# Forward transform as four 128x128 matrices, and ctx times wo one step earlier, in a cross-attention and mixture-of-experts kernel

## The chip, the cores and the metric

The kernel runs on one core of one Trainium2 chip. The metric is the device time of one execution in microseconds. TensorE multiplies matrices, VectorE (DVE) and ScalarE (ACT) work on tiles and can read TensorE's result banks (PSUM), GpSimd (POOL) works on tiles in SBUF and issues indirect transfers, and SyncE (SP) issues most of the plain transfers.

## The reference, cut to what matters

`x` and `ctx` are 4 batches of 512 tokens by 256 features, in float32. The first block is an attention by correlation:

```
xn = layernorm(x);  Q = xn @ wq;  K = ctx @ wk;  V = ctx @ wv      # 16 heads of 16 features
corr = irfft(rfft(Q over the 512 tokens) * conj(rfft(K)))          # per head and feature
top_vals, top_idx = top_k(corr, 6);  w = softmax(top_vals)
out[t] = sum_i w[i] * V[(t - top_idx[i]) % 16]                     # t is the feature within a head
x = x + out @ wo
```

The second block is a mixture of 4 experts, two per token:

```
logits = layernorm(x) @ wr + br;  the two best experts and their softmax gates
h = gelu(xhat @ w1[e] + b1[e]);  y = h @ w2[e] + b2[e];  x = x + sum gates * (y - c_sel + c_sum)
c = gelu(b1) @ w2 + b2                                             # what an expert gives for a zero input
```

## The kernel before, in words

The attention part runs over the batches b = 0 to 3, in a software pipeline written out by hand; each engine has its own list of steps, and semaphores join them. For each batch:

- `fold_x(b)`, `fold_ctx_early(b)` (VectorE, b = 0 and 2 for ctx) and `fold_ctx(b)` (GpSimd, b = 1 and 3) fold the 512 tokens, which lie as four blocks of 128: differences of blocks 0,1 and 2,3, their sums, and of these sums again sum and difference. `front(b)` on TensorE (L1194) multiplies the folded tiles by cosines and sines and fills one bank for each half of the features of ctx and of x; `from_bank` on ScalarE copies each bank to `spectra`. Two banks take turns.
- `project(b)` (TensorE, L1209) multiplies the spectra by wk and wq. `copy_k(b)` (ScalarE) copies the K half, `products(b)` (VectorE) multiplies the spectra, `cross_spectrum(b)` (GpSimd) joins the products, `inverse(b)` (TensorE, L1235) transforms back into the banks INV and INV+1.
- `evens_copy(b)` (ScalarE) and `top_lags(b)` (VectorE, L779) form the correlation, its six best lags and the matrix `mix` (`exp_top(b)` on ScalarE in between).
- `ctx_wo(b)` (TensorE, L1247) multiplies ctx by wo into the same INV banks, once the correlation is read; `copy_ctx_wo(b)` (ScalarE) copies it. `value_wo(b)` multiplies by wv, with the transposes of `mix` between its two halves; `attend(b)` applies the transposed mix. `add_att(b)` (VectorE, L815) adds the residual and takes the statistics for the second layernorm.
- `rsqrt` (GpSimd) and `norm_x1(b)` (ScalarE) normalise, `transpose_xhat(b)`, `copy_xhat(b)` and `logits(b)` give the router's logits, `choose(b)` (VectorE), `prefix(b)` (TensorE) and `route(b)` (VectorE) the row of each token, and `scatter(b)` (GpSimd, L412) writes the rows by expert with eight indirect transfers.

TensorE's order in step b is: project(b+1), transpose_xhat(b-1), ctx_wo(b), logits(b-1), value_wo(b), prefix(b-1), attend(b), half of inverse(b+1), front(b+2), the other half. In step 3 `unmoved` (products of gelu(b1) with w2) stands in place of the projection.

Beside this, w2 is split into a high and a low part in 16 stages: ScalarE issues the load of the next stage and rounds this one (`split_w2`, L512), VectorE subtracts (L763). Four stages belong to each step, at fixed places in both lists.

SP's queue takes x(b) and ctx(b) in turn with the outputs of the first block. Behind the third step it waits for the scatters of batches 0 and 1, loads the first two tiles of 256 rows, then b2 (`row_shift`), in this order. `row_shift_first` (VectorE, L1072) waits for b2, and `route(2)` stands behind it; the third column of the first tile's matmuls (`up(0)`) waits for `route(2)`'s first result (`s_rank`). The expert part then runs over tiles of 256 rows.

Of the kernel before, what the change touches and what calls it, by code (L numbers as in the profile page):

```python
# [43 lines left out]
for _name, _n in [("F_AA", P), ("F_AB", P), ("F_B", 2 * D), ("G_RE", D), ("G_IE", D), ("G_RO", D), ("G_IO", D),  # L44
                  ("IDENT", P), ("BLOCK", P), ("TRI", P), ("ONES", P), ("IOTA16", DH), ("LAG0", 1), ("NOTDC", 1),
                  ("EXPERT", E), ("REGION", NI * E), ("TOKEN", B * NI), ("TILE", NT)]:
    COLS[_name] = (_at, _at + _n)
    _at += _n
# [9 lines left out]
def xattn_ffn_kernel(nc, x, ctx_in, wq, wk, wv, wo, w1, b1, w2, b2, wr, br, consts, out):  # L58
    with ExitStack() as stack:
# [157 lines left out]

        s_cst, s_wqk, s_wvo, s_wr, s_b1, s_b2, s_w1 = [sem(n) for n in
# [62 lines left out]
        def _(sp):  # L281
            def load_x(b):
                if b >= 2:
                    sp.wait_ge(s_fx, b - 1)
                sp.dma_start(xn[:, b % 2, :, :], x[b].rearrange("(i p) d -> p i d", p=P)).then_inc(s_xin[b % 2], 16)
# [7 lines left out]
            def load_ctx(b):  # L293
# [3 lines left out]
                sp.dma_start(cs[:, b % 2, :, :], ctx_in[b].rearrange("(i p) d -> p i d", p=P)).then_inc(s_cin[b % 2], 16)  # L297
# [16 lines left out]
            load_residual(1)  # L314
            sp.wait_ge(s_blank, 2)
# [50 lines left out]
        def _(pool):  # L366
# [19 lines left out]
            def fold_ctx(b):  # L386
# [4 lines left out]
                step(nc.gpsimd.tensor_tensor(fct[:, :, :], c[:, 0:2, :], c[:, 2:4, :], ALU.add))  # L391
                nc.gpsimd.tensor_tensor(fc[:, 2:4, :], c[:, 0:2, :], c[:, 2:4, :], ALU.subtract)
                nc.gpsimd.tensor_tensor(fc[:, 0, :], fct[:, 0, :], fct[:, 1, :], ALU.add)
                step(nc.gpsimd.tensor_tensor(fc[:, 1, :], fct[:, 0, :], fct[:, 1, :], ALU.subtract))
# [33 lines left out]
            fold_ctx(1)  # L428
# [56 lines left out]
        def _(act):  # L485
# [70 lines left out]
            def copy_mix(b):  # L556
                act.wait_ge(s_mt, b + 1)
                nc_act(mixt[:, :, :], ps[:, INV, 0:D], ACT.Copy).then_inc(s_mtc, 1)
# [82 lines left out]
            nc_act(b1t[:, :, :], ps[:, INV + 1, 0:E * HC], ACT.Copy).then_inc(s_b1t, 1)  # L641
            evens_copy(0)
            exp_top(0)
            for b in range(B):
# [20 lines left out]
                if b < B - 1:  # L665
                    copy_ctx_wo(b)
                split_w2(4 * b + 1)
# [3 lines left out]
                if b + 2 < B:  # L671
                    norm_x(b + 2)
# [45 lines left out]
        def _(dve):  # L718
# [17 lines left out]

            def fold_ctx_early(b):
# [5 lines left out]
                c = cs[:, b % 2, :, :]  # L743
                step(v.tensor_tensor(fc[:, 2:4, :], c[:, 0:2, :], c[:, 2:4, :], ALU.subtract))
                step(v.tensor_tensor(corr[:, :, 0:D], c[:, 0:2, :], c[:, 2:4, :], ALU.add))
                v.tensor_tensor(fc[:, 0, :], corr[:, 0, 0:D], corr[:, 1, 0:D], ALU.add)
                v.tensor_tensor(fc[:, 1, :], corr[:, 0, 0:D], corr[:, 1, 0:D], ALU.subtract).then_inc(s_fc, 1)
# [5 lines left out]
            def fold_x(b):  # L753
# [3 lines left out]
                a = xn[:, b % 2, :, :]  # L757
# [763 lines left out]
```

## Time and profile before

| | us |
|---|---|
| median of 3 runs | 364.92 (364.73 to 365.32) |
| the profiled execution | 365.66 |
| its span | 363.6 |
| TensorE busy in the span | 343.1 (94%) |
| VectorE busy | 252.2 (69%) |
| ScalarE busy | 217.3 (60%) |
| GpSimd busy | 169.0 (46%) |

Times of the trace count from the span's start. The difference of 2.1 us between the execution and its span lies outside what the trace covers. The attention part lies in about the first 130 us, the expert part in the rest. A matmul in float32 is recorded as two passes, so "x8" may be four products; the matmuls are pipelined, so what a group takes of TensorE's time is the distance from its start to the start of the next group.

### The profile page before, as it was taken

Reading aid. Unit: us, or ns where it says so; the run is one execution under the profiler, and the core shown is the slowest. Engines: PE = TensorE matmul, PEld = TensorE weight load, DVE = VectorE, ACT = ScalarE, POOL = GpSimd, SP = SyncE. Lnnn points to the kernel's source line nnn. Section 1 sums busy time; section 2 is a strip of 40 time slices with the busy share of each in tenths; the row PEclk is TensorE's granted clock in tenths of the full one; section 3 lists DMA queues with packets and bytes.
Section 4 is the critical chain, followed back from the end, with each engine's and each line's share of the span. In section 5 each row is a group of like instructions: output and inputs, shape, how many; then the busy total and the mean of one; then the engine's idle time right before and its main releaser. Section 6 shows DMA issues by size and latency. Waiting matters only on the chain.

```text
span 363.6 us, 8196 instructions
## 1 busy us (share of the span) xinstructions
PE 343.1 (94%) x2463; PEld 319.5 (88%) x2464; DVE 252.2 (69%) x657; ACT 217.3 (60%) x438; POOL 169.0 (46%) x216
## 2 busy tenths in 40 slices
PE   7899999999989989999989999999999999999970
PEld 7798778778869689999988999999999999999960
DVE  4565788869799868979966665666656665567850
ACT  1432557456425557999387678667866686655450
POOL 3490611655817327178665424532454235424751
PEclk9999999999999999999999999999999999999996
DMA  8963354443523463173253233312331233112210
GB/s 279 387 202 108 102 188 163 130 131 153 183 86 111 136 194 105 47 206 61 47 119 60 16 58 58 48 16 50 58 53 16 42 44 41 30 17 31 29 14 0
DMA packets 25820, 34.70 MB, mean 95 GB/s; under 512 B 2976, under 2 KB 22336, under 8 KB 25792
## 3 DMA queue, kind: packets, MB, share of 16 engines
q0 software_dynamic: 7664, 12.67, 17.3%
q1 hardware_dynamic: 13776, 17.48, 15.2%
q10 hardware_dynamic: 4352, 4.20, 3.9%
q8 instruction: 14, 0.23, 0.3%
q14 instruction: 14, 0.11, 0.1%
HBM read 22.17 MB, written 12.56 MB: 96 GB/s over the span
## 4 chain that ended last, share of the span: by engine, by line
PE 76%; DMA 6%; DVE 5%; POOL 4%; issue 4%; ACT 1%; SPq 1%; DVEq 0%; ACTq 0%; POOLq 0%
PE banks L1421 8%; PE banks L1402 8%; PE banks L1420 8%; PE banks L1422 8%; PE banks L1403 8%; PE banks L1404 8%; PE banks L1230 8%; PE banks L1205 3%; PE banks L1253 3%; PE banks L1378 2%; PE banks L1399 2%; PE banks L1400 2%; DMA row_shift<-in_L_ffn_b 2%; POOL rows_by_expert L418 1%; DMA ctx_ring<-in_ctx 1%
## 5 line engine op out<-in xcount | busy, mean ns | idle before, releaser
L1420 PE MATMUL banks<-w2hi,hidden_hi 128*128 x280 | 78.9, 282 | 0.5 <-DVE hidden_lo L992 0.3
L1421 PE MATMUL banks<-w2lo,hidden_hi 128*128 x280 | 79.1, 283 | 0.0
L1422 PE MATMUL banks<-w2hi,hidden_lo 128*128 x280 | 79.1, 282 | 0.0
L1402 PE MATMUL banks<-xhat_hi,w1hi 128*128 128x256 f32 x256 | 73.8, 288 | 2.2 <-DVE rank L858 1.3
L992 DVE TENSOR_TENSOR hidden_lo<-hidden,hidden_hi 128x512 fp32r<-128x512 f32 (+1 forms) x76 | 48.6, 653 | 39.0 <-ACT hidden_hi L610 39.0
L1403 PE MATMUL banks<-xhat_lo,w1hi 128*128 128x256 f32 x256 | 72.4, 283 | 0.0
L1404 PE MATMUL banks<-xhat_hi,w1lo 128*128 128x256 f32 x256 | 72.4, 283 | 0.0
L455 POOL TENSOR_TENSOR y_gated<-y_shifted,gates_tile 128x256 f32<-128x256 f32 x35 | 31.9, 911 | 78.6 <-DVE y_shifted L1014 76.5
L464 POOL DMA_INDIRECT out<-y_gated,tokens_tile x35 | 57.4, 1641 | 15.7 <-issue 15.7
L623 ACT ACTIVATE hidden<-banks,b_tile 128x256 f32<-128x256 f32 x128 | 53.3, 467 | 17.1 <-PE banks L1404 16.7
L1420 PEld LDWEIGHTS banks<-w2hi,hidden_hi 128*128 128x128 f32 x280 | 53.2, 190 | 1.0 <-issue 1.0
L1422 PEld LDWEIGHTS banks<-w2hi,hidden_lo 128*128 128x128 f32 x280 | 52.6, 188 | 0.0
L1421 PEld LDWEIGHTS banks<-w2lo,hidden_hi 128*128 128x128 f32 x280 | 52.4, 187 | 0.0
L1402 PEld LDWEIGHTS banks<-xhat_hi,w1hi 128*128 128x128 f32 x256 | 49.0, 191 | 2.9 <-DVE rank L858 1.5
L1403 PEld LDWEIGHTS banks<-xhat_lo,w1hi 128*128 128x128 f32 x256 | 49.1, 192 | 0.0
L1404 PEld LDWEIGHTS banks<-xhat_hi,w1lo 128*128 128x128 f32 x256 | 49.0, 192 | 0.0
L1005 DVE TENSOR_TENSOR w1lo<-w1raw,w1hi 128x1024 fp32r<-128x1024 f32 x38 | 46.0, 1252 | 4.1 <-issue 3.5
L610 ACT ACTIVATE hidden_hi<-hidden 128x512 fp32r<-128x512 f32 (+1 forms) x76 | 45.5, 598 | 3.6
L418 POOL DMA_INDIRECT rows_by_expert<-rows_ring,positions x32 | 34.8, 1089 | 22.8 <-DVE rows_ring L877 13.0
L591 ACT ACTIVATE w1hi<-w1raw 128x1024 fp32r x38 | 38.2, 1052 | 7.3 <-issue 4.9
L600 ACT ACTIVATE xhat_hi<-banks 128x512 fp32r<-128x512 f32 (+1 forms) x19 | 10.6, 560 | 27.8 <-PE banks L1378 27.8
L499 ACT ACTIVATE spectra<-banks 128x512 f32<-128x512 f32 x16 | 9.6, 598 | 22.8 <-PE banks L1205 22.8
(218 smaller groups left out, 646.1 us busy)
## 6 DMA issues: line engine op xcount, KB each, us to landing
rows_in<-rows_by_expert SPq DMA_DIRECT2D x16, 261.0 KB, 3.7
w1raw<-in_L_ffn_w POOLq DMA_DIRECT2D x4, 1024.0 KB, 6.6
w_stage<-in_L_ffn_w ACTq DMA_DIRECT2D x16, 256.0 KB, 3.0
x_ring<-in_x SPq DMA_DIRECT2D x4, 512.0 KB, 5.4
ctx_ring<-in_ctx SPq DMA_DIRECT2D x4, 512.0 KB, 4.7
residual_ring<-in_x SPq DMA_DIRECT2D x4, 512.0 KB, 7.9
out<-residual_ring SPq DMA_DIRECT2D x4, 512.0 KB, 2.6
rows_by_expert<-blank_row SPq DMA_DIRECT2D x6, 261.0 KB, 4.7
```

What stands on the lines that cost most here:

```text
L418: pool.indirect_dma_start(out=rows[:, :], out_offset=bass.IndirectOffsetOnAxis(ap=pos[:, b, k, i:i + 1], axis=0), in_=pay[:, r, i, :], in_ ...
L464: pool.indirect_dma_start(out=out_rows, out_offset=bass.IndirectOffsetOnAxis(ap=idt[:, r, s, :], axis=0), in_=yg[:, r, s, :], in_offset=No ...
L610: nc_act(hhi[:, r, two, 0:n], hs[:, two, 0:n], ACT.Copy).then_inc(s_hhi, 1)
L623: nc_act(dst, src, ACT.Gelu, bias=b1c[:, r, h:h + 1]).then_inc(s_gelu, 1)
L992: v.tensor_tensor(hlo[:, r, two, 0:n], hs[:, two, 0:n], hhi[:, r, two, 0:n].bitcast(F32), ALU.subtract).then_inc(s_hlo, 1)
L1005: v.tensor_tensor(w1lo[:, r, c, :], w1raw[:, bass.ds(e, 1), c, :].rearrange("p a h -> p (a h)"), w1hi[:, r, c, :].bitcast(F32), ALU.subtra ...
L1402: mm(dst, w1hi[:, r, c, w], xhi[:, r, c, :], start=(c == 0), stop=False)
L1403: mm(dst, w1hi[:, r, c, w], xlo[:, r, c, :], start=False, stop=False)
L1404: last = mm(dst, w1lo[:, r, c, w], xhi[:, r, c, :], start=False, stop=(c == DC - 1))
L1420: mm(dst, hh, whi, start=(h == 0), stop=False)
L1421: mm(dst, hh, wlo, start=False, stop=False)
L1422: last = mm(dst, hl, whi, start=False, stop=(h == HC - 1))
```

## The change

The tokens 128 to 255 and 384 to 511 of each batch of x and ctx are laid out in reverse order on the host (and wo likewise), so that the folds pair t with L/2 - 1 - t, half a step off the grid. The spectrum then comes from four products of 128x128 for each bank, each with a folded part of its own, where before there were two of 128 and two of 256 columns. The first part of the constants shrinks from 768 to 512 columns. The fold has four operations on 512 elements of VectorE (two on 512 and two on 256 before); on GpSimd it has six.

Further: `ctx_wo(0)` comes ahead of `inverse(0)`, and `ctx_wo(b+1)` ahead of `attend(b)`; the copy of it on ScalarE moves with it, and the second w2 split of each step stands behind it. `value_wo(b)` is split into its halves, the first ahead of `logits(b-1)`. The ctx of batch 1 is folded on VectorE in place of GpSimd; GpSimd folds ctx of batch 3 in step 0 already. The statistics, rsqrt and normalisation of x of batches 2 and 3, and the loads of x and ctx, are earlier in their lists.

```diff
-                        quarters = bank[:, 0:2 * P].rearrange("p (r h n) -> p r h n", r=2, h=2)
-                        mm(quarters[:, :, 0, :], f[:, 0, w], const("F_AA"), start=True, stop=True)
-                        mm(quarters[:, :, 1, :], f[:, 1, w], const("F_AB"), start=True, stop=True)
-                        for k in range(2):
-                            last = mm(bank[:, 2 * P:4 * P], f[:, 2 + k, w],
-                                      const("F_B")[:, k * D:(k + 1) * D], start=(k == 0), stop=(k == 1))
+                        for k, (part, matrix) in enumerate(SPECTRUM):
+                            last = mm(bank[:, k * P:(k + 1) * P], f[:, part, w], const(matrix), start=True, stop=True)
```

VectorE's fold, for x and for ctx of batches 0, 1 and 2, and the start of its list:

```diff
+            folding = corr[:, :, :].rearrange("p c (i d) -> p (c i) d", i=2)
+            def fold(dst, a, done, n):
+                v.tensor_tensor(folding[:, 0:2, :], a[:, 0:2, :], a[:, 2:4, :], ALU.add)
+                step(v.tensor_tensor(folding[:, 2:4, :], a[:, 0:2, :], a[:, 2:4, :], ALU.subtract))
+                v.tensor_tensor(dst[:, SUM_EVEN:SUM_ODD + 1, :], folding[:, 0:4:2, :], folding[:, 1:4:2, :], ALU.add)
+                v.tensor_tensor(dst[:, DIF_EVEN:DIF_ODD + 1, :], folding[:, 0:4:2, :], folding[:, 1:4:2, :],
+                                ALU.subtract).then_inc(done, 1)
+                dve.wait_ge(done, n)
...
             stats_x(1)
+            fold_ctx_early(1)
+            products(0, (0,))
             fold_x(1)
-            products(0)
+            products(0, (1,))
+            stats_x(2)
...
-                if b + 2 < B:
-                    stats_x(b + 2)
+                if b == 0:
+                    stats_x(3)
```

GpSimd:

```diff
             rsqrt(1, mv, vare, rstd, nmr, s_mv, s_rstd, s_xn)
-            fold_ctx(1)
...
             cross_spectrum(0)
+            rsqrt(2, mv, vare, rstd, nmr, s_mv, s_rstd, s_xn)
             for b in range(B):
                 if b + 1 < B:
                     cross_spectrum(b + 1)
+                if b == 0:
+                    rsqrt(3, mv, vare, rstd, nmr, s_mv, s_rstd, s_xn)
                 if b + 2 < B:
-                    rsqrt(b + 2, mv, vare, rstd, nmr, s_mv, s_rstd, s_xn)
-                    if b + 2 != 2:
-                        fold_ctx(b + 2)
                     load_w1(b + 2)
                 rsqrt(b, mv2, vare2, rstd2, nmr2, s_mv2, s_rstd2, s_xhat)
+                if b == 0:
+                    fold_ctx(3)
```

ScalarE, in step b:

```diff
-                if b < B - 1:
-                    copy_ctx_wo(b)
-                split_w2(4 * b + 1)
                 copy_value_wo(b, (0,))
                 copy_mix(b)
                 copy_value_wo(b, (1,))
-                if b + 2 < B:
-                    norm_x(b + 2)
+                if b + 1 < B:
+                    copy_ctx_wo(b + 1)
+                split_w2(4 * b + 1)
+                if b == 0:
+                    norm_x(3)
                 split_w2(4 * b + 2)
```

TensorE, in step b:

```diff
-                ctx_wo(b)
+                value_wo(b, 0)
                 if b:
                     logits(b - 1)
-                value_wo(b)
-                if b:
+                else:
+                    ctx_wo(1, (0,))
+                transpose_mix(b)
+                value_wo(b, 1)
+                if b == 0:
+                    ctx_wo(1, (1,))
+                    attend(b)
+                elif b + 1 < B:
+                    ctx_wo(b + 1)
                     prefix(b - 1)
-                attend(b)
+                    attend(b)
+                else:
+                    attend(b)
+                    prefix(b - 1)
```

SP:

```diff
             load_residual(1)
+            load_x(2)
             sp.wait_ge(s_blank, 2)
...
+            load_x(3)
+            load_ctx(2)
+            load_ctx(3)
             for b in range(B - 1):
-                if b + 2 < B:
-                    load_x(b + 2)
-                    load_ctx(b + 2)
                 x1_out(b)
```

## Rows read from the trace of the kernel before

**Rows 1.** Busy time by stretch: stretch, length, engines' busy time, clock, DMA share, GB/s.
```profile
0.00:27.80 27.80, 23.94 (x133) 21.51 (x134) 15.15 (x39) 8.64 (x15) 15.62 (x30) 1.00 0.83 291
27.80:130.50 102.70, 101.11 (x520) 81.50 (x519) 82.61 (x282) 51.84 (x112) 44.84 (x63) 1.00 0.42 137
```

**Rows 2.** Chain of waits, 100 to 170 us: start, us, what.
```profile
105.77 1.23 DVE residual_ring L819
...
120.56 3.83 DMA rows_by_expert<-rows_ring,positions
...
127.13 5.61 DMA row_shift<-in_L_ffn_b
```

**Rows 3.** Timeline of TensorE at the first tile: start, us, what, idle before.
```profile
133.65 0.39 PE L1402 MATMUL banks<-xhat_hi,w1hi 128*128 128x256 f32 x1 [1.32 <-DVE rank L858]
```

**Rows 4.** Timeline of TensorE in step 1.
```profile
56.14 1.89 PE L1230 MATMUL banks<-wk_s,spectra 128*128 128x256 f32 x8
...
63.05 1.04 PE L1291 MATMUL banks<-constants,rows_ring 128*128 128x128 f32 x8
63.92 3.62 PE L1253 MATMUL banks<-wo_s,ctx_ring 128*128 128x256 f32 x16
67.38 1.84 PE L1302 MATMUL banks<-wr_s,xhat_t 128*128 128x4 f32 x16
69.08 1.96 PE L1270 MATMUL banks<-ctx_wo,wv_s 128*128 128x512 f32 x4
```

**Rows 5.** Timeline of TensorE in the front of batch 2.
```profile
49.62 1.03 PE L1205 MATMUL banks<-constants,folded_ctx 128*128 128x256 f32 x4
50.49 0.38 PE L1202 MATMUL banks<-constants,folded_ctx 128*128 128x128 f32 x2
```

**Rows 6.** Timeline of TensorE at the start.
```profile
1.03 6.11 PE L1336 MATMUL banks<-even_part 128*128 128x128 f32 x36 [1.03 <-DVE even_part L1092]
...
12.83 0.49 PE L1202 MATMUL banks<-constants,folded_x 128*128 128x128 f32 x2 [1.68 <-DVE folded_x L761]
```

**Rows 7.** Timeline of VectorE: a 256-element operation, and two on 512.
```profile
12.36 0.42 DVE L761 TENSOR_TENSOR folded_x<-x_ring 128x256 f32<-128x256 f32 x1
...
63.50 0.68 DVE L776 TENSOR_TENSOR products<-banks,k_spectrum 128x512 f32<-128x512 f32 x1
64.10 0.68 DVE L777 TENSOR_TENSOR products<-banks,k_spectrum 128x512 f32<-128x512 f32 x1
```

**Rows 8.** Timeline of ScalarE and its DMA queue (ACTq) in step 1.
```profile
60.40 0.38 ACTq L509 DMA_DIRECT2D w_stage<-in_L_ffn_w  x1
...
64.66 0.64 ACT L519 ACTIVATE w2hi<-w_stage 128x512 fp32r<-128x512 f32 x1 [2.12 <-DMA w_stage<-in_L_ffn_w]
65.20 1.06 ACT L499 ACTIVATE xhat_t<-banks 128x512 f32<-128x512 f32 x2
```

**Rows 9.** Timeline of VectorE from route(0) to the end of top_lags(2).
```profile
78.45 0.17 DVE L858 TENSOR_TENSOR rank<-banks,constants 128x16 f32<-128x16 f32 x1
...
80.91 1.22 DVE L819 TENSOR_TENSOR residual_ring<-banks,residual_ring 128x1024 f32<-128x1024 f32 x1
...
83.90 0.39 DVE L785 TENSOR_TENSOR corr<-even_part,banks 128x256 f32<-128x256 f32 x1
...
85.75 1.28 DVE L789 MAX8 top_values<-corr 128x8 f32<-128x512 f32 x2
...
91.38 0.68 DVE L766 TENSOR_TENSOR w2lo<-w_stage,w2hi 128x512 fp32r<-128x512 f32 x1
```

**Rows 10.** DMA issues, 100 to 130 us: count, KB each, median us to landing.
```profile
w_stage<-in_L_ffn_w ACTq DMA_DIRECT2D x5, 256.0 KB, 2.8
```

**Rows 11.** Timeline of VectorE: the same operation in choose(0) and in choose(1).
```profile
70.93 0.18 DVE L845 TENSOR_TENSOR chosen<-onehot 128x16 f32<-128x16 f32 x1
...
99.82 1.71 DVE L845 TENSOR_TENSOR chosen<-onehot 128x16 f32<-128x16 f32 x1
```

**Rows 12.** Timeline of GpSimd: the fold of ctx of batch 3.
```profile
72.75 1.27 POOL L391 TENSOR_TENSOR folding_ctx<-ctx_ring 128x512 f32<-128x512 f32 x1 [1.05 <-DMA ctx_ring<-in_ctx]
```

More of the change, by code:

```diff
@@ L216, in log_bank, with mix_bank @@
             return LOGL if b == B - 1 else LOG
+        def mix_bank(b):
+            return INV if b == B - 1 else QEV
         s_cst, s_wqk, s_wvo, s_wr, s_b1, s_b2, s_w1 = [sem(n) for n in
@@ L390, in fold_ctx @@
                 c = cs[:, b % 2, :, :]
[L391 to L394, printed above, removed]
+                for op, total, difference in ((ALU.subtract, SUM_ODD, DIF_ODD), (ALU.add, SUM_EVEN, DIF_EVEN)):
+                    step(nc.gpsimd.tensor_tensor(fct[:, :, :], c[:, 0:2, :], c[:, 2:4, :], op))
+                    nc.gpsimd.tensor_tensor(fc[:, total, :], fct[:, 0, :], fct[:, 1, :], ALU.add)
+                    step(nc.gpsimd.tensor_tensor(fc[:, difference, :], fct[:, 0, :], fct[:, 1, :], ALU.subtract))
                 nc.gpsimd.memset(mhalf[:, :, :], -0.5).then_inc(s_fc, 1)
@@ L742, in fold_ctx_early @@
                     dve.wait_ge(s_dfull, use_of["front", b - 1, 1] + 1)
[L743 to L747, printed above, removed]
+                fold(fc, cs[:, b % 2, :, :], s_fc, b + 1)
             def stats_x(b):
@@ L767, in split_w2, with products @@
                                 ALU.subtract).then_inc(s_w2, 1)
-            def products(b):
-                for eo in range(2):
+            def products(b, eos=range(2)):
+                for eo in eos:
                     dve.wait_ge(s_kq, 4 * b + 2 * eo + 2)
@@ L1245, in inverse, with ctx_wo @@
                     last.then_inc(s_inv, 1)
-            def ctx_wo(b):
-                pe.wait_ge(s_corr, 2 * b + 2)
-                for c in range(DC):
+            def ctx_wo(b, cs_=range(DC)):
+                if b:
+                    pe.wait_ge(s_corr, 2 * b)
+                for c in cs_:
+                    if b == 0 and c == 1:
+                        pe.wait_ge(s_b1t, 1)
                     for half in range(2):
@@ L1256, in ctx_wo, with transpose_mix, value_wo @@
                     last.then_inc(s_cwo, 1)
-            def value_wo(b):
+            def transpose_mix(b):
                 if b + 1 < B:
-                    pe.wait_ge(s_prod, 2 * b + 4)
-                for c in range(DC):
-                    if c == 1:
-                        pe.wait_ge(s_mix, b + 1)
-                        for k in range(DC):
-                            last = nc.tensor.transpose(ps[:, INV, k * P:(k + 1) * P], mix[:, k, :], ident)
-                        last.then_inc(s_mt, 1)
-                    for d in range(DC):
-                        pe.wait_ge(s_cwoc, 2 * b + d + 1)
-                        last = mm(ps[:, ATT + c, :], wv_s[:, d, c * P:(c + 1) * P],
-                                  cwo[:, d, :, :].rearrange("p a n -> p (a n)"), start=(d == 0), stop=(d == DC - 1))
-                    last.then_inc(s_vwo, 1)
+                    pe.wait_ge(s_prod, 2 * b + 3)
+                pe.wait_ge(s_mix, b + 1)
+                for k in range(DC):
+                    last = nc.tensor.transpose(ps[:, mix_bank(b), k * P:(k + 1) * P], mix[:, k, :], ident)
+                last.then_inc(s_mt, 1)
+            def value_wo(b, c):
+                if b + 1 < B:
+                    if c == 0:
+                        pe.wait_ge(s_kev, 2 * b + 4)
+                    else:
+                        pe.wait_ge(s_prod, 2 * b + 4)
+                for d in range(DC):
+                    pe.wait_ge(s_cwoc, 2 * b + d + 1)
+                    last = mm(ps[:, ATT + c, :], wv_s[:, d, c * P:(c + 1) * P],
+                              cwo[:, d, :, :].rearrange("p a n -> p (a n)"), start=(d == 0), stop=(d == DC - 1))
+                last.then_inc(s_vwo, 1)
             def attend(b):
@@ L1509, with mirrored @@
     laid = dict(inputs)
+    def mirrored(a):
+        a = _np.array(a, copy=True).reshape(-1, 2, P, D)
+        a[:, 1] = a[:, 1, ::-1].copy()
+        return a
+    laid["x_mirrored"] = mirrored(inputs["x"]).reshape(B, L, D)
+    laid["ctx_1024"] = mirrored(inputs["ctx_1024"]).reshape(B, L, D)
+    laid["L0_xattn_wo"] = mirrored(inputs["L0_xattn_wo"]).reshape(D, D)
     for name in ("L0_xattn_wq", "L0_xattn_wk", "L0_xattn_wv"):
```

56 lines of the change are left out of this document (28 added, 28 removed).

## The prediction

> **What bounds the kernel now.** I read the table of stretches first. From 27.8 to 130.5 us TensorE is busy 101.1 of 102.7 us [rows 1]: the attention part looks bound by TensorE, and every matmul taken out should shorten it. The chain of waits contradicts this at one place [rows 2]. It runs over `add_att(2)`, which adds batch 2's attention (VectorE, 105.77), passes through statistics, GpSimd's rsqrt and eight scatters of batch 1 (landed 124.39), two tile loads and then the load of b2 behind them on SP's queue (127.13, 5.61 us), and comes back to TensorE at 133.65 [rows 3]. That is 27.9 us from `add_att(2)` to the resumption of the first tile's matmuls, with no TensorE work in it. TensorE stands 1.32 us in front of it today [rows 3]. So two paths of nearly the same length arrive at 133.65, and a shorter TensorE path alone can't bring it forward: `add_att(2)` has to start earlier. After 133.65 the change edits nothing; I carry that part over whole. The question is when `add_att(2)` starts, now 105.77.
>
> **The price of the transform.** In the stretch of one step [rows 4] the eight transpose passes of 128 columns take 0.87 us (63.05 to 63.92): 0.109 a pass, two passes a product, weights loaded for each. A bank of the front is now two 128-column products (0.43) and two of 256 columns (0.87, 49.62 to 50.49 [rows 5]), 1.30 in all; afterwards four of 128, 0.87. Sixteen banks save 16 x 0.43 = 6.9 us of TensorE. That weight loads would hold the shorter passes is excluded: logits' 16 passes of 4 columns take 1.70 [rows 4], 0.106 each. For the steps below: a pass of 256 columns takes 0.216 (ctx_wo's 16 in 3.46), so inverse, as large, 3.46 too, project's 32 6.9, and four passes of 512 (half of value_wo, or attend) 1.73.
>
> **Startup.** Four banks of the first front save 1.74. TensorE already waits 1.68 for `folded_x` [rows 6], so ctx's half (0.87) only lengthens that wait. The fold itself grows on VectorE: two 256-element operations (0.42) become 512-element ones (0.68, spaced 0.60) [rows 7], 0.4 to 0.5 us per fold and on the path for x of batch 0. Left: 0.45. The second front saves its 1.74, since VectorE has ctx(1) folded while it would have waited for the normalised x. Gain after the first inverse: 2.2. The smaller first constants (four 128-column matrices for 768 columns) I take at nothing: x, not they, comes last. The early load of x(2) runs beside the weights' loads; I take that at nothing too, under the cover of the 12 us until wo is used, and without it a few tenths.
>
> **Batch 0.** `ctx_wo(1)` goes ahead of `attend(0)`: 16 passes, 3.46 us (63.92 to 67.38 [rows 4]), moved and not added. `front(2)` gains 1.74, but ScalarE now reaches the spectrum copies late: copy of ctx_wo(1), split of w2, normalisation of x(3), another split stand before them. A bank is filled every 0.87 us and copied in 0.60, so the third one waits; bounds 0.05 (ScalarE on time) and 0.6 (the w2 stage lands late); I take 0.25. Gain 3.7, so project(2) starts at 56.14 + 3.46 - 3.7 = 55.9.
>
> **Batch 1: where the cover goes.** Before, TensorE ran transposes (0.87), ctx_wo (3.46), then logits(0). Now only value_wo's half (1.73) stands between. TensorE is there at 55.9 + 6.91 + 0.87 + 1.73 = 65.4. But logits needs the copy of xhat on ScalarE, which stands in its queue behind `split_w2(4)`. That split began at 64.66, because its 256 KB were issued at 60.40, behind the table load for exp; the copies took 65.20 to 66.26 [rows 8]. So TensorE waits 0.9 at least where it had 1.1 to spare. Upstream two things move the split: b=0's longer VectorE list, and GpSimd's fold of ctx(3), which is moved from 72.75 onto `top_lags(1)`; together 0 to 2.1 (below), taken as 0.4. Logits(0) starts at 66.8, ends 68.5; transposes of mix 0.22, value_wo's other half 1.73, ctx_wo(2) 3.46: that last ends at E2 = 73.9.
>
> **One turn from E2 to E3.** `split_w2(5)` now stands on ScalarE behind the copies of ctx_wo(2), so VectorE, which has it ahead of `fold_x(3)`, is idle some 3 us and starts at E2: copy 0.15 + 0.5, split 0.6, w2lo 0.7 (E2 + 1.95). Then fold_x 2.65 (four of 0.60 to 0.73); route and a w2lo 2.45 (78.45 to 80.91); add_att and statistics 3.0 (to 83.90); corr 1.3; max to mix 5.65 (85.75 to 91.38) [rows 9]; w2lo 0.7, split_w2(8) 1.05 with its issue, copies 1.06: logits(1) at E2 + 19.9. TensorE's own list (prefix 0.4, attend 1.8, inverse 3.5, front 3.6, project 6.9, transposes 0.9, value_wo 1.7) needs only 18.8, the prefix an estimate from three or four passes as short as logits'. VectorE and ScalarE set the turn. With logits, mix, value_wo and ctx_wo behind (7.1) E3 = 73.9 + 27.0 = 100.9.
>
> **Batch 2.** Again split_w2(9) waits for the copies: E3 + 1.95, route and w2lo 2.45: `add_att(2)` at 105.3 to 105.4. This needs w2's stage 10, issued at E3 + 0.15, to land by E3 + 3.1; the median in this stretch is 2.8 [rows 10]; at the 4.3 of 60.40 to 64.66 it costs 0.7. Against 105.77 the chain starts 0.4 earlier. TensorE comes to its end with some 4 us to spare, VectorE's own way to the b2 sum (table, w1 split, add_att(3)) with about 1. I keep -0.3.
>
> **Sum.** 6.9 saved on TensorE less 0.9 lost in the first wait, 0.9 in folds (0.4) and bank waits (0.5), 1.4 + 1.1 at two logits, 0.7 beside, leaves about 1.9 at E3, and the splits behind it take 1.6: -0.3. The profiled execution took 365.66 (span 363.6); the median of the runs is 364.92. 364.92 - 0.3 = 364.6 us; its own range, from the bounds above, 363.4 to 365.8.
>
> **Contention.** What the trace shows: during GpSimd's cross-spectrum operations VectorE's `chosen`, 16 elements wide and 0.17 us elsewhere, took 1.71 [rows 11]; folding operations of GpSimd last 1.27 [rows 12]. The Trainium skill, SBUF — State Buffer, section Who interferes with whom, says that a tensor_tensor with both inputs in SBUF contends with GpSimd's reads and that the loser waits out the whole instruction. By that rule fold_ctx(3) blocks up to four such operations of `top_lags(1)`; the trace agrees as far as that row goes.
>
> **Rivals.**
> 1. *GpSimd's fold blocks `top_lags(1)`: slower.* GpSimd's fold has six operations of 0.7 to 1.27, some 5.5 us, starting about 57.3; the last four VectorE operations before mix(1) come at 61.5 to 63. Price: one 1.5 us block, as in the row, and a shorter one, 2.1 on mix(1) where 0.4 is counted, so +1.6 on E2 and all behind: -0.3 + 1.6 = +1.3, 366.2. It decides as soon as the block exceeds 0.7. For it: the 1.71. Against: most of top_lags has run by then.
> 2. *TensorE waits less and gets `add_att(2)` forward.* Without the two logits waits E3 is 98.8 to 99.1 and the chain starts 2.1 earlier: 362.8. For it: ScalarE's 0.9 rests on one DMA of 4.3 us that shared its time with two loads of x moved away here. Against: VectorE's turn of 27.0.
> 3. *The full TensorE saving*: -6.4 (6.9 less 0.5), 358.5. Against it the 27.9 us of latency, and ctx_wo, now ahead of attend(2), which takes 3.46 of cover out from under it.
> 4. *The clock.* TensorE's first wait grows from 1.68 to about 2.6; the granted clock was 1.00 throughout the first 27.8 us, 1.2 GHz only in the warm-up's earlier passes (36 in 6.11 us, 0.170 each against 0.109) [rows 6]. If it fell, project(0) costs up to 2.2 more, on the path of all the rest: 366.8. The Trainium skill, TensorE: Matmul & The Clock Gate, section What's actually happening, has idle time return the clock to its lower level; no row here shows such a fall after 1.68.
>
> **Chances.** Forecast 0.50 (0.17 of it faster by over 0.2%, 0.30 within, 0.03 slower), rival 1 0.22 (0.04 within, 0.18 slower), rival 2 0.18, rival 3 0.06, rival 4 0.04. 0.2% (0.73 us) is about what this kernel's runs tell from no change. Faster 0.41, same 0.34, slower 0.25. The range 362.2 to 367.0 leaves out rival 3 and the far ends.
>
> **What would show it.** Right: sixteen banks at 0.87 us; a TensorE wait of 1 to 1.5 us for ScalarE's xhat copy ahead of logits(0) and logits(1); VectorE idle for w2hi at 71 to 75; `add_att(2)` at 105 to 106; b2's landing again last before TensorE resumes near 133.3. Wrong: no wait at the logits (rival 2); `top_lags(1)` with operations of over 1 us (rival 1); a granted clock under 1.00 before 25 us (rival 4); TensorE resuming before 131 with b2 landed earlier, or the time moved in the tile part, which I took as unchanged.

## The result and the profile after

The changed kernel takes 369.98 us (median of 4 runs, 369.30 to 371.01); the kernel before took 364.83 beside it. The ratio is 1.0141, with a 95% interval of 1.0115 to 1.0168. The forecast was 364.6, with a range of 362.2 to 367.0: wrong in size, and wrong in sign.

The saving on TensorE is there. The stretches that answer to [rows 1] (columns as there) have 5.0 us less of TensorE work in a stretch 0.5 us longer, and a granted clock of 0.97 where it had been 1.00:

```profile
0.00:27.80 27.80, 22.25 (x138) 20.63 (x140) 19.70 (x51) 9.31 (x17) 12.97 (x26) 1.00 0.92 328
27.80:131.00 103.20, 96.11 (x478) 75.53 (x477) 80.25 (x263) 50.46 (x109) 47.09 (x63) 0.97 0.37 117
```

The chain of waits of after at the places of [rows 2]. It again runs through `add_att(2)`, now 109.42 against 105.77; what stands in front of it is new, a DMA of w2's stage that lands and an exp on ScalarE. Behind it the chain is another one than in [rows 2]: it goes over batch 3's lag search to `attend(3)`, and not over the scatters and b2:

```profile
100.85 3.47 PE banks L1267 x16
104.34 2.69 DMA w_stage<-in_L_ffn_w
107.08 0.51 issue
107.59 0.20 ACT exp_gap L590
...
109.42 1.23 DVE residual_ring L832
...
127.09 2.70 PE banks L1299 x4
```

The first tile's second group of matmuls, 133.65 in [rows 3], starts at 137.58: `add_att(2)` is 3.65 us later, this 3.93, and the span is 4.2 longer (367.8 against 363.6). Nearly the whole loss is there when `add_att(2)` starts. At 137.58 TensorE does not wait any more: its first group ends there. The b2 path comes at the same moment, for VectorE's `rank`, which stands behind b2, is done at 137.52, so two paths of equal length still meet:

```profile
137.36 0.16 DVE L871 TENSOR_TENSOR rank<-banks,constants 128x16 f32<-128x16 f32 x1
```

Timeline of TensorE of after at the first inverse, and in step 1, answering to [rows 4]:

```profile
26.80 3.72 PE L1267 MATMUL banks<-wo_s,ctx_ring 128*128 128x256 f32 x16
30.36 0.59 PE L1254 MATMUL banks<-constants,cross_spectrum 128*128 128x256 f32 x2
...
33.81 1.89 PE L1242 MATMUL banks<-wk_s,spectra 128*128 128x256 f32 x8
...
65.02 1.88 PE L1290 MATMUL banks<-ctx_wo,wv_s 128*128 128x512 f32 x4
68.38 1.95 PE L1322 MATMUL banks<-wr_s,xhat_t 128*128 128x4 f32 x16 [1.49 <-ACT xhat_t L508]
70.19 0.67 PE L1278 MATMUL banks<-constants,mix 128*128 128x128 f32 x2
70.65 3.35 PE L1290 MATMUL banks<-ctx_wo,wv_s 128*128 128x512 f32 x4
73.84 3.62 PE L1267 MATMUL banks<-wo_s,ctx_ring 128*128 128x256 f32 x16
```

The same half of `value_wo`, four passes of 512 columns, takes 1.88 at 65.02 and 3.35 at 70.65, behind the wait for ScalarE. The stretches of two microseconds say why (columns as in [rows 1], the clock third from the end): 0.55 and 0.60 of full speed is mostly the lower level, 1.2 GHz, and at 74 the clock is back.

```profile
68.00:70.00 2.00, 1.62 (x15) 1.62 (x15) 1.27 (x3) 0.82 (x2) 1.92 (x3) 1.00 0.24 79
70.00:72.00 2.00, 2.00 (x7) 1.33 (x8) 1.56 (x6) 0.38 (x1) 1.93 (x4) 0.55 0.00 0
72.00:74.00 2.00, 2.00 (x4) 0.83 (x3) 1.83 (x15) 0.00 (x0) 1.10 (x2) 0.60 0.16 14
74.00:76.00 2.00, 2.00 (x11) 1.75 (x10) 0.19 (x2) 0.83 (x2) 0.00 (x0) 1.00 0.75 279
```

That fall costs 2 x 0.45 + 2 x 0.40 = 1.7 us. A second of the same size (0.56 and 0.59, from 128 to 132) follows a wait of 2.68 for mix_t ahead of `attend(3)`; as the b2 path ends at the same moment, this second fall alone can hardly have cost time in this profile. Before the change no stretch of the attention part was under 1.00.

Rival 1 came true as well. Timelines of after, VectorE in `top_lags(1)`, then GpSimd's fold of ctx of batch 3 beside it:

```profile
59.84 0.73 DVE L804 TENSOR_SCALAR neg_max<-top_values 128x2 f32<-128x2 f32 x1
...
61.93 0.68 DVE L808 TENSOR_SCALAR lag_mod<-top_lags,constants 128x16 int32<-128x16 uint32 x1
...
62.85 0.77 DVE L810 TENSOR_TENSOR hits<-lag_mod,constants 128x192 f32<-128x192 int32 x1
```
```profile
58.47 1.27 POOL L400 TENSOR_TENSOR folding_ctx<-ctx_ring 128x512 f32<-128x512 f32 x1
...
61.30 1.27 POOL L400 TENSOR_TENSOR folding_ctx<-ctx_ring 128x512 f32<-128x512 f32 x1
```

In `top_lags(2)`, free of the fold, the first of these three takes 0.17, the second 0.23, the third 0.36. From MAX8 to the end of `mix` it is 7.15 us with the fold beside it, 5.65 in [rows 9]. This lies on TensorE's path. ScalarE's `split_w2(4)` waits for VectorE's w2lo, which stands behind `mix`, and the copies of xhat that logits(0) waits for stand behind that split. Timeline of ScalarE of after:

```profile
66.73 0.63 ACT L528 ACTIVATE w2hi<-w_stage 128x512 fp32r<-128x512 f32 x1 [2.65 <-DVE w2lo L779]
```

### The profile page after: what moved, and what is told of

It is laid out like the page before. It is cut to its first block, busy times and chain, and to the rows that moved or that the text cites. A ratio compares the mean times of both kernels' runs of the same rounds, so it can differ in the third digit from the quotient of the medians.

```text
span 367.8 us, 8206 instructions
## 1 busy us (share of the span) xinstructions
PE 341.1 (93%) x2463; PEld 317.2 (86%) x2464; DVE 259.2 (70%) x661; ACT 217.3 (59%) x438; POOL 169.9 (46%) x213
## 4 chain that ended last, share of the span: by engine, by line
PE 70%; DVE 14%; issue 4%; ACT 4%; DMA 2%; POOL 2%; ACTq 1%; DVEq 0%; POOLq 0%
PE banks L1431 8%; PE banks L1450 8%; PE banks L1449 8%; PE banks L1432 8%; PE banks L1451 8%; PE banks L1433 8%; PE banks L1267 4%; PE banks L1290 2%; PE banks L1242 2%; PE banks L1407 2%; PE banks L1428 2%; PE banks L1429 2%; DVE stats L741 2%; PE banks L1322 2%; PE banks L1218 1%
## 5 line engine op out<-in xcount | busy, mean ns | idle before, releaser
L464 POOL TENSOR_TENSOR y_gated<-y_shifted,gates_tile 128x256 f32<-128x256 f32 x35 | 32.5, 929 | 78.2 <-DVE y_shifted L1027 76.2
L473 POOL DMA_INDIRECT out<-y_gated,tokens_tile x35 | 57.4, 1640 | 15.5 <-issue 15.5
L1451 PEld LDWEIGHTS banks<-w2hi,hidden_lo 128*128 128x128 f32 x280 | 52.6, 188 | 0.0
L389 POOL TENSOR_SCALAR var_eps<-mean_var 128x4 f32<-128x4 f32 x8 | 2.7, 341 | 47.5 <-DVE mean_var L744 47.3
```

The lines of the kernel that those rows point to most:

```text
L473: pool.indirect_dma_start(out=out_rows, out_offset=bass.IndirectOffsetOnAxis(ap=idt[:, r, s, :], axis=0), in_=yg[:, r, s, :], in_offset=No ...
L1451: last = mm(dst, hl, whi, start=False, stop=(h == HC - 1))
```

## The experiments

Times are medians; "before" is the kernel before, run beside each of them at 365.0 to 365.1. Where idle matmuls are added, their results are never read; they only keep TensorE busy while it would wait. Ten of the eighteen times fell in none of the ranges that had been set for them (e1, e3, e5, e8, e9, e10, e13, e14, e15, e18). Steps of about 1 us between two of these kernels lie within their intervals, and are read below only together with the traces.

**e1, the transform alone, and e2, the order alone.** e1 is the kernel before with the four matrices, the mirrored inputs and the new folds; e2 is the changed kernel with the old transform and folds.

> The kernel before with the four 128x128 matrices and the new folds alone; every list of steps stays in its old order (GpSimd folds ctx of batches 1 and 3, now in six operations). Theory A (the order is what costs, the transform gains): a front bank takes 0.87 us, ctx_wo still covers the wait before logits, so the granted clock stays at 1.00; some 3 to 5 us faster than before, 360 to 362. Rival B (the longer folds hold the fronts up and eat the saving): 364 to 367, with TensorE waiting for folded_x or folded_ctx in front of the fronts by 1.5 us or more each.

> The kernel before with the new order alone (ctx_wo a step ahead, value_wo split, ctx(1) on VectorE, loads and normalisation of x earlier); the transform is the old one with 768 columns a bank. Theory A: the order loses by itself, as TensorE waits before logits and the clock may fall: 368 to 373, so transform and order differ by over 6 us. Rival B (the folds are what costs): 363 to 366.

Measured: e1 370.9 (1.0167, 1.0118 to 1.0217), e2 369.8 (1.0127, 1.0095 to 1.0159). The halves alone cost 5.9 and 4.7 us, and both together 5.15: the new transform, which parts the changed kernel from e2, brings nothing there (370.0 against 369.8). e2's profile has no fall of the clock ahead of 126, and its first lag search (MAX8) begins at 36.23, 3.4 later than before, and its `add_att(2)` at 109.13: most of what the order costs is not the clock. In e1 the clock falls three times, each behind a TensorE wait (2.6, 1.95 and 1.27 us), and GpSimd's fold, now of six operations, stands beside VectorE's fold of x. Timeline of VectorE in e1, then of GpSimd:

```profile
19.29 0.93 DVE L745 TENSOR_TENSOR corr<-x_ring 128x512 f32<-128x512 f32 x1 [4.40 <-ACT x_ring L495]
20.14 1.75 DVE L746 TENSOR_TENSOR corr<-x_ring 128x512 f32<-128x512 f32 x1
21.93 1.10 DVE L747 TENSOR_TENSOR folded_x<-corr 128x512 f32<-128x512 f32 x1
22.95 1.21 DVE L748 TENSOR_TENSOR folded_x<-corr 128x512 f32<-128x512 f32 x1
```
```profile
19.75 1.60 POOL L396 TENSOR_TENSOR folding_ctx<-ctx_ring 128x512 f32<-128x512 f32 x1
21.43 1.06 POOL L397 TENSOR_TENSOR folded_ctx<-folding_ctx 128x256 f32<-128x256 f32 x1
22.45 1.17 POOL L398 TENSOR_TENSOR folded_ctx<-folding_ctx 128x256 f32<-128x256 f32 x1
```

4.9 us for a fold that takes 2.7 where GpSimd is quiet (e17 below). Both of them wait: GpSimd's 1.60 and 1.06 were 1.26 and 0.72 in the half ahead of it.

**e3, e4 and e5, one cause each taken out of the changed kernel.**

```diff
 e3, ScalarE:
+                split_w2(4 * b + 1)
                 copy_value_wo(b, (0,))
...
-                split_w2(4 * b + 1)
 e4, GpSimd: fold_ctx(3) from step 0 to step 1, where it stood before
 e5, TensorE: 10 idle matmuls ahead of the first transform of x,
     7 ahead of logits(0) to (2), 11 ahead of attend(3)
```

> The changed kernel with one edit: ScalarE's second w2 split of each step stands ahead of the copies of value_wo and ctx_wo again. Theory A (the place of this split in ScalarE's list delays VectorE, which was idle 3 to 4 us for it in steps 1 and 2): folds, add_att and top_lags of the next batch start up to 3 us earlier, add_att(2) at 106 to 107 in place of 109.4, and 366 to 368 us. Rival (the waits before logits and the clock alone): the wait before logits(0), which comes ahead of it in the lists, stays, and with it 369 to 370.

> The changed kernel with GpSimd's fold of ctx(3) back in step 1, behind the cross spectrum, in place of step 0. Theory A (the fold blocks VectorE's small operations of top_lags(1)): max to mix takes 5.6 to 5.7 us in place of 7.1, the wait before logits(0) falls from 1.5 to under 0.5 and the clock stays at 1.00 there; 366 to 367.5. Rival (no blocking that matters, since exp's table load holds the same chain): under 0.4 us, 369.5 to 370.

> The changed kernel with dummy 128-column matmuls (results never read) in three of TensorE's waits: 10 ahead of the first front's x half (2.2 us into a wait of 2.6), 7 ahead of each logits(0 to 2) (1.5 us), 11 ahead of attend(3) (2.4 us into 2.7). Theory A (TensorE's new waits let its granted clock fall to half, and each fall costs 1.7 us of matmul time): no stretch under 1.00 before the end, 366 to 367.5 us. Rival (the waits alone cost, the clock's falls lie where another engine is last): 369.5 to 370.5.

Measured: e3 368.25 (1.0079, 1.0051 to 1.0107), e4 369.53 (1.0135, 1.0100 to 1.0169), e5 368.84 (1.0108, 1.0083 to 1.0132), against 1.0141 of the changed kernel. e3 has `add_att(2)` at 107.68, 1.7 earlier, though the clock fell there from 70 to 76 too: the place of the second split, which also sets when the third one's stage lands and `exp_gap` comes, is worth 1.7. e4's runs spread over 3.3 us and settle nothing by their time. Its profile does tell: with the fold gone from beside it, MAX8 to the end of `mix` takes 5.97, and logits(0) comes at 67.16 in place of 68.38, behind a wait of only 0.31. But the clock falls there all the same. Timeline of TensorE in e4, then the stretch behind:

```profile
67.16 1.95 PE L1322 MATMUL banks<-wr_s,xhat_t 128*128 128x4 f32 x16 [0.31 <-ACT xhat_t L508]
```
```profile
70.00:72.00 2.00, 2.00 (x3) 0.68 (x3) 2.00 (x1) 0.00 (x0) 2.00 (x3) 0.50 0.01 4
```

So at this place the clock falls without a long wait too; what stands between the wait and the fall in all these profiles is logits, 16 passes of 4 columns. In the kernel before logits follow with no wait, and the clock stays. e5's profile has no stretch under 1.00 from 60 to 160. Logits(0) comes at 68.24, as late as in the changed kernel, and the turn's start behind it (`prefix(0)`) at 75.47 in place of 77.30. The median is 1.1 lower, but the intervals of the two ratios overlap. The idle matmuls also cost a little: logits(1) begins at 95.90, though its copies were done at 95.04.

**e6, e1 with idle matmuls** ahead of the first transform of x (10), inverse(0) (8) and the logits (7).

> The transform alone (old order) with dummy matmuls in its waits: 10 ahead of the first x half, 8 ahead of inverse(0), 7 ahead of logits(0 to 2). Theory A: the three falls of the clock (5.1 us of matmul time by the stretches) go; 365 to 367, and what stays above the kernel before is the blocking of fold_x(1) by GpSimd's six-operation fold. Rival: under 1 us better than 370.9.

Measured: 371.57 (1.0174, 1.0158 to 1.0190), no fall of the clock and no gain. Either the falls were not what e1 lost, or the idle matmuls took as much as they gave; e6 alone does not tell (e13, e14 and e17 below do). Its lag searches begin at 35.0, 59.4, 89.7 and 114.8; before, at 32.8, 57.4, 85.8 and 110.1.

**e7 and e8, the order mended.** e7: e3's and e4's edits, `exp_gap` ahead of the third split, b2's load ahead of the scatter wait. e8: e7 with e5's idle matmuls.

> The changed kernel with four edits of lists, no dummies: w2's second split early on ScalarE, GpSimd's fold of ctx(3) in step 1, exp_gap ahead of the third split, and b2 loaded ahead of SP's wait for the scatters. Theory A (the order, where it can be mended, gives its gain): 363.5 to 366; add_att(2) at 104 to 106, and b2 no longer last before the first tile. Rival (the clock falls anyway where waits stay): 366.5 to 368.5.

> The four edits of lists and the dummy matmuls together. Theory A (both costs are separate and add up): 2 to 3 us under the mended kernel without dummies, 361 to 363.5, faster than the kernel before. Rival (dummies only fill what the mended order has emptied): the same as without them within 0.5.

Measured: e7 367.69 (1.0060, 1.0040 to 1.0079), e8 366.67 (1.0042, 1.0027 to 1.0056). In e8 the lag searches begin at 35.2, 58.5, 87.0 and 111.5. From the first to the fourth it is 76.2 us, before it was 77.2; the first one begins 2.4 late. In e7's profile the clock was low at 14 to 18, and again from 120 to 131, for some 10 us, the longest fall of all (a wait of 2.19 lies inside it).

**e9, ctx times wo of batch 0 back behind inverse(0)** in the changed kernel, and **e10**, the same in e7.

```diff
-            ctx_wo(0)
             inverse(0)
...
+                if b == 0:
+                    ctx_wo(0)
                 value_wo(b, 0)
```

> The changed kernel with one edit: ctx times wo of batch 0 is put back behind inverse(0) and project(1). In the changed kernel it stood at 26.80 to 30.36 us ahead of inverse(0), whose spectra were ready at 27.69; the first lag search then began at 35.09 instead of 32.81 us. Theory A (the whole VectorE and ScalarE chain starts late for that, and every later step inherits it): the first lag search begins at 32 to 33 us, all later ones about 2 us earlier than in the changed kernel, time 367.2 to 368.5 against 370.0. Rival B (TensorE's own order in step 0 does not matter, since batch 0 is bound elsewhere, by TensorE's late ctx times wo): the time stays at 369.3 to 370.5. The granted clock may still fall after TensorE's waits; each fall costs 1 to 2 us in either theory.

> The mended order of e7 (second W2 weights' first split ahead of the value copies, exp ahead of the third split, GpSimd's fold of ctx(3) a step's worth later, b2's load ahead of the scatter wait) and, with it, ctx times wo of batch 0 back behind inverse(0). Theory A: about 2 us off e7's 367.7, so 365.3 to 366.3, with the clock still falling once or twice. Rival B (the late start was paid for elsewhere): 367.2 to 368.2.

Measured: e9 374.8 (1.0282, 1.0248 to 1.0316), the slowest of all; e10 366.7 (1.0055, 1.0028 to 1.0081). Both expectations of e9 were missed. Its first lag search does begin at 32.52, but the second at 63.21, where the changed kernel has 58.52. Timeline of ScalarE in e9, then of TensorE:

```profile
50.97 0.37 ACTq L518 DMA_DIRECT2D w_stage<-in_L_ffn_w  x1
...
55.17 0.63 ACT L528 ACTIVATE w2hi<-w_stage 128x512 fp32r<-128x512 f32 x1 [3.07 <-DMA w_stage<-in_L_ffn_w]
```
```profile
56.71 3.65 PE L1218 MATMUL banks<-constants,folded_x 128*128 128x128 f32 x16 [2.51 <-ACT spectra L508]
```

The copies that free TensorE's banks stand behind a split that waits 3.07 for its DMA; TensorE waits 2.51 for them, and the clock falls (3.65 for 16 passes that take 1.95). In e10, with the mended order on ScalarE, the first lag search begins at 32.48 and that wait is gone (54.09, none). It gains 1.0 on e7, half of what was expected, with overlapping intervals. In its profile `add_att(2)` is at 105.71, where the kernel before has 105.77, and the execution is 0.5 longer (366.15 against 365.66), with the clock low from 124 to 128 behind a wait of 3.20.

**e11, e12 and e15, the waits that were left.** e11: e10 with 10 and 11 idle matmuls ahead of the first transform of x and of attend(3). e12: e11 with ScalarE's `copy_xhat(b - 1)` ahead of `split_w2(4 * b)`. e15: e12 and TensorE's `attend(b)` ahead of `prefix(b - 1)`.

> As e10, with idle matmuls (their result is not read) only ahead of the first transform of x (10) and ahead of attend(3) (11), where the clock fell. Theory A: no fall there, 0.5 to 1.5 us less than e10: 364.2 to 365.5, level with the kernel before or just under it. Rival (the fall does not lie on the path that sets the end): equal to e10 within 0.3 us.

> As e11, and ScalarE copies the normalised x of the next batch ahead of the second weight's split in steps 1 and 2, so that TensorE's wait ahead of logits(0) (1.49 us in the changed kernel) goes. Theory A (that wait and the fall of the clock behind it are the last loss in batch 0): 363.2 to 364.8, under the kernel before. Rival (ScalarE and VectorE set the pace, TensorE's wait only moves behind logits): within 0.4 us of e11.

> e12 with TensorE's prefix(b-1) put behind attend(b) in steps 1 and 2 as well. In e12 it stood ahead of it, waited 1.68 us for VectorE's choice of batch 0, and attend(1) and the next inverse ran behind a fall of the clock (76 to 82 us). Theory A: that fall goes, 1 to 2 us less, 364.0 to 365.5 (e12 366.5), level with the kernel before. Rival (another wait takes its place): 366 to 367.

Measured: e11 366.88 (1.0061, 1.0035 to 1.0086), e12 366.54 (1.0039, 1.0018 to 1.0059), e15 365.87 (1.0033, 1.0016 to 1.0051). No step gains more than 0.7, e11 gains nothing on e10, and e12 and e15 miss the times that they were given. e11 and e15 remove the waits that they name; in e12 the wait ahead of logits(0) is gone too, but in e11's profile it had been only 0.26. Each time something else shows up. In e11's profile the clock fell behind those 0.26 and logits (0.50 from 70 to 72), and once more at 196 to 200 in the expert part, behind a wait of 3.02. In e12's profile TensorE waited 1.68 ahead of the prefix and the clock was 0.50 from 78 to 80; in e15 it is 1.00 there. The runs of one of these kernels range over 3 to 5 us (e12: 364.45 at a mean clock of 0.990, 369.11 at 0.982), those of the kernel before over 1.5 to 1.9.

**e13 and e14, the matmuls alone.** The kernel before with its own order and folds; only the matmuls of the front are swapped. The spectra are then not the reference's.

```diff
-                        quarters = bank[:, 0:2 * P].rearrange("p (r h n) -> p r h n", r=2, h=2)
-                        mm(quarters[:, :, 0, :], f[:, 0, w], const("F_AA"), start=True, stop=True)
...
+                        for k in range(4):
+                            last = mm(bank[:, k * P:(k + 1) * P], f[:, k, w], const("F_AA" if k % 2 else "F_AB"), start=True, stop=True)
```

> The kernel before, its order and its folds unchanged; only the front's matmuls are swapped for four of 128x128 per bank (on the old matrices and old folded parts, so the spectra are not the reference's, and the choice of lags and experts may differ). It takes 6.9 us of matmuls from TensorE and touches no other engine; with the transform alone (e1) VectorE's and GpSimd's folds had changed too. Theory A (VectorE and ScalarE set the pace, TensorE only waits more and its clock falls; e1's loss is partly the folds'): 364.5 to 368, lag searches at the times of the kernel before within 0.7 us where the clock stays up. Rival B (TensorE sets the pace, e1 lost it all to its folds): 358 to 361.

> As e13, with matmuls whose result is not read ahead of the first transform of x (10), of the first inverse (8) and of the logits (7 each), so that the granted clock has no reason to fall. Theory A (the pace is VectorE's and ScalarE's, and the clock is the rest): 363.5 to 365.5, at most 1.5 us under the kernel before, and under e13 by what its falls cost. Rival B (TensorE's work saved is time saved): 358 to 361.

Measured: e13 363.70 (0.9953, 0.9937 to 0.9968), e14 366.22 (1.0040, 1.0022 to 1.0059). Both lie outside both of their ranges. The 6.9 us less of TensorE work, as the prediction counts them, give back 1.3 in e13. Theory B wanted 4 to 7, theory A nothing. e13's four lag searches begin at 32.5, 55.9, 84.1 and 108.6, so 1.5, 1.6 and 1.4 ahead of the kernel before from the second on: about one front's saving, gained once in step 0, and never again. In step 1 TensorE waits 1.40 for GpSimd's fold of ctx(3) (at 77.06), where it waited 0.52 before. The idle matmuls of e14 hold the clock and cost more than they bring (logits(0) at 67.32, in e13 66.06): they were on the path.

**e16, the order of e15 with the old transform**, without idle matmuls.

> The order of e15 without its idle matmuls, with the old transform (matrices and folds of the kernel before). Theory A (TensorE's saving is worth nothing in an order whose pace VectorE and ScalarE set): 364 to 367, within 1 us of e15 to either side. Rival B (e15 gains by the transform): 3 us or more above e15.

Measured: 369.40 (1.0122, 1.0102 to 1.0142). Here the transform is worth 3.5 us, where theory A wanted less than 1; the clock fell once in e16's profile, behind the 3.2 us ahead of attend(3). So how much the transform brings depends on the order: nothing in the changed kernel's, up to 3.5 in e15's (with e15's idle matmuls in it); in the old one its matmuls bring 1.3, and with GpSimd's longer folds it loses 5.9.

**e17 and e18, the transform in the old order with every fold on VectorE.** e17 is e1, and VectorE folds ctx of batches 1 and 3, the latter where it waited 3.1 us for ScalarE before. Half of `products(0)` stands ahead of `fold_x(1)`, as in the changed kernel. e18 adds 10 idle matmuls at the first x.

```diff
 GpSimd:
-            fold_ctx(1)
...
-                    if b + 2 != 2:
-                        fold_ctx(b + 2)
 VectorE:
+            fold_ctx_early(1)
+            products(0, (0,))
             fold_x(1)
-            products(0)
+            products(0, (1,))
...
+                if b == 1:
+                    fold_ctx_early(3)
```

> The transform alone in the old order, as e1, but VectorE folds ctx of batches 1 and 3 too, and GpSimd folds nothing. (ctx of batch 1 ahead of fold_x(1), as in the changed kernel; ctx of batch 3 ahead of fold_x(3), where VectorE waited 3.1 us for ScalarE in the kernel before.) Theory A (e1's 7.2 us over e13 are GpSimd's six-instruction folds, blocking VectorE and blocked by it): first lag search at 32.5 to 33 us, the fourth within 1.5 us of e13's 108.6, time 363.5 to 366. Rival B (VectorE's own longer folds, two whole 128x1024 stages instead of one and a half, cost it in every step): 367 to 370.

> As e17, with 10 matmuls whose result is not read ahead of the first transform of x, the one place where e13 and the changed kernels all waited over 2 us. Theory A (a fall of the clock at 13 to 18 us delays the first lag search or its project): 0 to 1.2 us under e17, 363 to 365.5. Rival (the start has slack there, and VectorE's folds set it): equal to e17 within 0.4 us.

Measured: e17 364.76 (0.9991, 0.9975 to 1.0008), e18 365.36 (1.0005, 0.9990 to 1.0021). e17 is 6.1 us faster than e1. The clock is not the reason: e6 and e14 have the same idle matmuls and no fall, and e6, with the new folds partly on GpSimd, is 5.4 above e14. Lag searches at 32.6, 57.0, 85.1 and 108.0. Timeline of VectorE in e17, the same fold as in e1 above:

```profile
21.89 0.68 DVE L742 TENSOR_TENSOR corr<-x_ring 128x512 f32<-128x512 f32 x1
22.48 0.69 DVE L743 TENSOR_TENSOR corr<-x_ring 128x512 f32<-128x512 f32 x1
23.21 0.77 DVE L744 TENSOR_TENSOR folded_x<-corr 128x512 f32<-128x512 f32 x1
23.90 0.68 DVE L745 TENSOR_TENSOR folded_x<-corr 128x512 f32<-128x512 f32 x1
```

Its clock still fell once, at 13 to 17 us behind the first x, and e18, where it does not fall, is no faster (0.6 slower, where its rival allowed 0.4): at that place the fall seems to be under cover. e17 is the best version that computes the reference, and it is level with the kernel before.

## Why the prediction was wrong

**The price of the transform** was nearly right. The two halves of a front, two banks each, start at 81.19 and 83.08, and the next group at 84.94: 0.93 to 0.95 us a bank with the gap between the halves, where the forecast had 0.87, against 1.31 before. That makes 5.9 for the sixteen rather than 6.9. Right were also the first x, which waited 2.59 for its fold (forecast 2.6), and the turn from E2 to E3, 26.84 (forecast 27.0).

**Startup** was 1.1 off: project(1) at 33.81, forecast 32.7. 0.6 of it is a wait for `fold_x(1)`, which was late because GpSimd's rsqrt(1) took 2.8 us, not 1.95, beside VectorE's fold of ctx(1) (`rstd` 1.34, elsewhere 1.04); the other 0.5 is not traced. The larger omission is another one. `ctx_wo(0)` stands ahead of inverse(0) from 26.80 to 30.36, while the last cross spectrum was ready at 27.7. I counted the startup as a gain of 2.2 for TensorE; for VectorE it was a loss of 2.3, since the first lag search begins at 35.09, not 32.81. e9 and e10 give it back (32.5); only in the mended order is the time 1.0 lower with it, and that within the intervals.

**Batch 1** is the step that failed most. Logits(0) came at 68.38 behind a wait of 1.49 (forecast 66.8 behind 1.4). That the two waits agree is luck. I gave 0.9 of it to the landing of w2's stage and 0.4 to VectorE's longer list and the fold beside `top_lags(1)`; in after the split waits for VectorE's w2lo behind `mix`, and in e4, without the fold beside it, logits(0) comes 1.2 earlier behind 0.31. So the fold was priced at a share of 0.4 and cost 1.2. E2 came at 77.30, not 73.9. Of these 3.4, 1.6 were there at the logits, 1.2 of them the fold's, and 1.7 is the fall of the clock behind them, which I had at nothing; in e5, with the same logits(0) and no fall, E2 is 1.8 earlier. I had the clock as rival 4, but only for the first x, where it did not fall in that run. I did not ask it of the two waits that my own forecast made, taking the row of 1.68 at the start, behind which nothing fell, as good for 1.4. The Trainium skill, TensorE: Matmul & The Clock Gate, section What's actually happening, has idle time take the clock down; here the trace agrees, behind waits of 1.49 and 2.68. In e4 it fell behind 0.31 and logits, so the length of the wait alone does not tell when.

**Batch 2**: `add_att(2)` at 109.42 = E3 + 5.28, forecast E3 + 4.4. Of the missing 0.9, 0.70 is VectorE's wait for `exp_gap`, which stands on ScalarE behind the third split; the rest is spread over small operations. That split's DMA was issued at 104.34 and took 2.69, about as allowed; I asked whether it would land in time for the split, and not what stood behind the split on its engine.

```profile
107.05 0.63 ACT L528 ACTIVATE w2hi<-w_stage 128x512 fp32r<-128x512 f32 x1 [1.60 <-DMA w_stage<-in_L_ffn_w]
107.59 0.19 ACT L590 ACTIVATE exp_gap<-gap 128x4 f32<-128x4 f32 x1
```
```profile
107.81 0.17 DVE L885 TENSOR_SCALAR den<-exp_gap 128x4 f32<-128x4 f32 x1 [0.70 <-ACT exp_gap L590]
```

**The sum.** 109.42 - 105.35 = 4.1 at `add_att(2)`: E2 holds 3.4, the turn -0.2, `exp_gap` and what is around it 0.9. The profiled execution is 4.45 above its forecast (369.81 against 365.66 - 0.3), so 0.4 is added behind it, where I had taken the rest as unchanged. The sign that b2's landing would be last before TensorE goes on did not come clearly: the two paths arrive together, 4.3 later than forecast. The time is 5.4 above the forecast: those 4.45, 0.74 by which the profiled execution of before stood above its median, and 0.2 by which this one stands below its own.

**The basis.** From 101.1 busy of 102.7 us I followed TensorE's saving step by step to where VectorE cuts it off. e13 shows what the row is worth: with the matmuls gone and nothing else touched, 1.3 of 6.9 us come back, and from the second lag search to the fourth it takes 52.7 us, before 52.6. My reading is that VectorE and ScalarE need as long for a turn, and that TensorE's full row came of an order that fits the work around them; e16, where the transform is worth 3.5 in another order, shows that this does not hold for every order, and why it differs there was not traced.

**Rival 1** was right in mechanism, at 1.2 to 1.5 us (5.97 in e4 and 5.65 in [rows 9] against 7.15), where it had 2.1. In e4's profile `add_att(2)` is 1.4 earlier (108.06); what that brings in time could not be told. But GpSimd's fold is the larger part of what the transform costs: e1 to e17, 6.1 us, with the earlier half of `products(0)` in it, which was not tried apart. In e1's rows both sides are late in turn, VectorE's 0.69 as 1.75, GpSimd's 1.26 as 1.60. By the Trainium skill's rule (SBUF — State Buffer, Who interferes with whom) the loser waits out the other's whole instruction. The row of 1.75 agrees: GpSimd's operation of 1.60 ends at 21.35, and VectorE's, begun at 20.14, ends 0.54 later, about what one takes alone (0.60 from start to start). How the other rows divide was not worked out. Rivals 2 and 3 fell. Rival 2's E3 of 98.8 to 99.1 was also not the sum of the forecast's terms: 73.9 less 1.4, with 18.8 and 7.1 behind, is 98.4.

## What to carry to other kernels

A TensorE busy for 98% of a stretch need not be its bound: swap its work for less, touching nothing else, before rebuilding an order on the saving (here 1.3 of 6.9 us). Price a cheaper matmul with all that feeds it, above all on an engine that slows the one that sets the pace: with its fold of six operations on GpSimd the transform lost 5.9 us, with every fold on VectorE nothing. Ask of each wait that a forecast creates not only its length, but what stands behind it on its engine, and whether the clock falls. And where a forecast number comes true, see in the trace whether it came by the path that was given for it: the 1.4 at logits(0) did not.

## What the runs showed of the hardware

A granted clock of 0.50 to 0.60 over about 3.5 us, which took some 1.7 us of matmul time, followed TensorE waits of 1.27 to 3.2 us in many places; in e7 it stayed low for some 10 us. The wait does not decide it alone. The clock also fell behind waits of 0.31 and 0.26 with logits' 16 passes of 4 columns behind them (e4, e11), and it stayed at 1.00 behind waits of 1.67 (e2), 1.77 (e6) and 1.55 (e10). At the same first x (a wait of 2.4 to 2.6) it stayed at 1.00 in the profiles of the changed kernel, e4, e9 and e10, and fell in those of e1, e3, e7, e13 and e17.

The runs of e10 to e12 spread over 4.7 to 5.0 us, where the kernel before has 1.5, and their slow runs have the lower mean clock: in e10 0.971 to 0.973 at 368.0 to 369.7 us, 0.979 to 0.985 below that. Other kernels with a fall in their profile spread less, over fewer runs (e16 1.5, e3 1.3), so that the clock makes the spread is likely, not shown.

Seven to 11 short matmuls whose result nobody reads kept the clock up in their places (e5, e6, e8, e14, e15, e18), but in no pair did they lower the time by more than 1.1 us. On the path, in e14, they cost 2.5.
